# The last stage of a four-stage transformer kernel: context parts read from DRAM, normalised rows turned by a transfer, the gating product made together with half of the dense product, low rank one batch later

**Trace summary.** One profiled execution on the slowest core, in us unless ns is written; L12 is line 12 of the kernel. 1 busy time (PEld: TensorE's weight loads), 2 busy tenths in 40 slices (PEclk: granted clock), 3 DMA queues, 4 the chain that ended last, 5 costly groups with the idle time before them and its releaser, 6 DMA issues.

```text
span 1915.8 us, 36623 instructions
## 1 busy us (share of the span) xinstructions
PE 1883.7 (98%) x13646; PEld 1241.7 (65%) x13646; DVE 1162.1 (61%) x2460; ACT 735.3 (38%) x1528; POOL 723.6 (38%) x719
## 2 busy tenths in 40 slices
PE   8999999999999999999999999999999999999998
PEld 3478888886556555555655547676666676666665
DVE  5745555535777777777778864434343445556554
ACT  5421111223565565656556531111111334444441
POOL 0000000212666665666666430101010247666672
PEclk9999999999999999999999999999999999999999
DMA  7435444534323343222235353333333686566661
GB/s 240 146 104 144 127 129 126 146 118 92 72 70 72 74 101 91 68 72 70 69 79 139 96 154 113 117 108 107 109 106 107 180 276 189 189 199 214 206 209 38
DMA packets 342045, 242.83 MB, mean 127 GB/s; under 512 B 272718, under 2 KB 309582, under 8 KB 337452
## 3 DMA queue, kind: packets, MB, share of 16 engines
q1 hardware_dynamic: 314812, 228.70, 41.8%
q10 hardware_dynamic: 27120, 12.60, 2.4%
HBM read 177.01 MB, written 57.94 MB: 123 GB/s over the span
## 4 chain that ended last, share of the span: by engine, by line
PE 86%; ACT 3%; DVE 2%; DMA 2%; issue 1%; POOL 0%; SPq 0%; DVEq 0%; ACTq 0%
PE a_pr L751 14%; PE b_kv_ps L1151 9%; PE c_x_ps L1628 9%; PE b_kv_ps L1155 9%; PE d_f_ps L2070 9%; PE b_o_ps L1197 7%; PE c_t_ps L1649 7%; PE d_a_ps L1855 3%; PE a_pr L747 3%; PE b_s_ps L1170 3%; PE c_f_ps L1682 3%; PE b_s_ps L1183 2%; PE b_s_ps L1181 2%; PE d_s_ps L1823 2%; DMA t_scratch<-c_tT 1%; DVE d_y3T L2025 1%
## 5 line engine op out<-in xcount | busy, mean ns | idle before, releaser
L941 POOL TENSOR_TENSOR b_probT<-b_exp,b_probT 128x448 f16<-128x448 f32 (+2 forms) x256 | 261.7, 1034 | 272.2 <-ACT b_probT L993 270.5
L503 POOL TENSOR_TENSOR cT<-ctx_raw,cT 128x375 f16<-128x375 f32 x256 | 219.6, 889 | 99.6 <-ACT cT L498 98.6
L1155 PE MATMUL b_kv_ps<-wkv_p,cT 128*128 128x384 f16 (+1 forms) x1152 | 226.6, 325 | 0.0
L1151 PE MATMUL b_kv_ps<-cT,wkv_p 128*128 128x375 f16 x1152 | 223.0, 322 | 1.1 <-DVE b_kT L1051 1.1
L751 PE MATMUL a_pr<-a_yT,proj_q_p 128*128 128x256 f16 x2016 | 221.2, 273 | 0.0
L751 PEld LDWEIGHTS a_pr<-a_yT,proj_q_p 128*128 128x128 f16 x2016 | 197.3, 98 | 23.6
L1197 PE MATMUL b_o_ps<-b_probT,b_v 128*128 128x448 f16 (+5 forms) x768 | 186.4, 352 | 0.0
L2070 PE MATMUL d_f_ps<-wo_early,d_y3T 128*112 128x512 f16 x768 | 176.2, 383 | 0.0
L1155 PEld LDWEIGHTS b_kv_ps<-wkv_p,cT 128*128 128x128 f16 (+1 forms) x1152 | 126.1, 109 | 76.8
L991 ACT ACTIVATE b_exp<-b_s_ps 128x448 f32<-128x448 f32 (+2 forms) x256 | 139.2, 544 | 80.4 <-PE b_s_ps L1183 70.1
L1151 PEld LDWEIGHTS b_kv_ps<-cT,wkv_p 128*128 128x128 f16 x1152 | 111.9, 97 | 87.7 <-DVE b_kT L1051 1.5
(11 more groups left out here) (215 smaller groups left out, 3065.3 us busy)
## 6 DMA issues: line engine op xcount, KB each, us to landing
ctx_raw<-in_ctx_t SPq DMA_DIRECT2D x32, 1500.0 KB, 7.8
d_cn_raw<-in_ctx_nat SPq DMA_DIRECT2D x32, 512.0 KB
b_qT<-qk_scratch SPq DMA_DIRECT2D x32, 336.0 KB, 4.4
o_scratch<-b_o SPq DMA_DIRECT2D x128, 84.0 KB, 1.9
qk_scratch<-a_heads SPq DMA_DIRECT2D x70, 144.0 KB, 2.1
d_cn_raw<-in_ctx_nat SPq DMA_DIRECT2D x16, 476.0 KB
x_scratch<-c_x SPq DMA_DIRECT2D x14, 512.5 KB, 3.6
tiles_in<-in_x SPq DMA_DIRECT2D x14, 512.0 KB, 4.7
```

The lines of the kernel that those rows point to most:

```text
L503: pool.tensor_tensor(cT[:, p, 1, k, 0:S], ctx_raw[:, k, :], cT[:, p, 0, k, 0:S], ALU.subtract).then_inc(split_lo, 1)
L941: pool.tensor_tensor(pT[0:m, c, 1, :], ex[0:m, c, :], pT[0:m, c, 0, :], ALU.subtract).then_inc(p_lo, 1)
L1151: last = mm(kv_ps[:, k % 2, 0:S], wkv_p[:, w, d, k * P:(k + 1) * P], cT[:, p, u, d, 0:S], start=(r == 0), stop=(r == BLOCK - 1))
L1155: last = mm(kv_ps[0:n, k % 2, 0:KW], cT[:, p, u, d, a:a + n], wkv_p[:, w, d, KW:2 * KW], start=(r == 0), stop=(r == BLOCK - 1))
```

**Starting point.**

| what | value |
|---|---|
| time, median of 3 | 1918.98 us (1917.43 to 1920.46) |
| the profiled execution | 1917.62 us, span 1915.8 us |
| PE busy over the span | 1883.7 us (98%) |
| weight loads / DVE / ACT / POOL busy | 65% / 61% / 38% / 38% |
| granted TensorE clock, mean | 0.996 |
| 1600 to 1700 us: PE / DVE / ACT / POOL busy | 99.74 / 57.81 / 43.98 / 69.28 us |
| 1600 to 1700 us: DMA share, rate | 0.62, 198 GB/s |
| 1880 to 1916 us: PE busy | 29.61 us |

**Computes.**

```python
x = x + tanh(g_xattn[0]) * L0_xattn(layernorm(x), ctx, Wq, Wk, Wv, Wo)
x = x + tanh(g_ffn[0])   * L0_ffn(layernorm(x), scales, codes)
x = x + tanh(g_xattn[1]) * L1_xattn(layernorm(x), ctx, Wq, bq, Wk, bk)
x = x + tanh(g_ffn[1])   * L1_ffn(layernorm(x), W, b, A, B, gate_w, gate_b)

def L1_xattn(text, features, ...):            # D = 1024
    attn = softmax((text @ Wq.T + bq) @ (features @ Wk.T + bk).T / 32)
    return attn @ features

def L1_ffn(x, W, b, A, B, gate_w, gate_b):    # RANKS = (8, 16, 32, 64), TOPK = 1
    out = x @ W.T + b
    probs = softmax(x @ gate_w.T + gate_b)
    routing_weights, selected = top_k(probs, 1)
    routing_weights = routing_weights / sum(routing_weights)
    lora = stack([x @ A[:r].T @ B[:, :r].T for r in RANKS])
    return out + lora[selected] * routing_weights
```

**Change tried.** Stage b stores the two f16 parts of each transposed context batch, padded to 376 columns, in DRAM; stage d loads these and splits nothing of it. DVE's normalised rows are split in row layout by ACT and POOL and turned by a transposing DMA; only batch 0 is still turned by PE. The 1092 columns of dense and gating weights stand side by side; the first 512 are the first half, the other 580 are computed as two groups of 290, the second of which ends with the 68 gating and low-rank-input columns. In slot s PE does, for batch s-1, the second half at the end, and for batch s-2 the first half and the low rank. The bias is a row of the low-rank weights. The natural context's splitting on ACT and POOL is ordered anew.

```diff
+AG = LR + NG
+SPLIT = (D + AG - HALF) // 2
+FED = ((0, HALF), (HALF, HALF + SPLIT), (HALF + SPLIT, D))
...
+                def store_parts(sp, p, b):
+
+                    sp.wait_ge(split_lo, KD * (b + 1))
+                    sp.dma_start(c_s[bass.ds(b, 1), :, :, :, :].rearrange("b p l k s -> (b p) (l k s)"),
+                                 cT[:, p, :, :, :].rearrange("p l k s -> p (l k s)")).then_inc(parts_stored[p], 16)
...
             def scores_begun(pe, j, p, s):
-                pe.wait_ge(split_lo, KD * (s + 1 + B))
+                pe.wait_ge(parts_loaded[p], 16 * (j + 1))
...
# sync, stage d
+                    if later(s):
+                        sp.wait_ge(y3_lo, s)
+                        sp.dma_start(y3T[p].rearrange("p l k r -> p (l k) r"), y3_p.rearrange("p l c -> p (l c)"),
+                                     transpose=True).then_inc(y3_turned[p], 16)
...
# gpsimd, stage d
                     if later(s):
                         prob_trailing(pool, s)
+                    if isinstance(s, int) and s in (1, 2):
+                        natural_low(pool, s % 2, s, range(1, 3))
                     if later(s) and inside(s + 1, B):
-                        for k in range(KD):
-                            split_low(pool, 1 - p, s + 1 + B, k)
+                        natural_low(pool, 1 - p, s + 1, range(1))
                     if later(s):
                         norm3_root(pool, Q, s)
-                    if later(s) and inside(s + 1, B):
-                        pool.wait_ge(y3_ready, s + 1)
-                        natural_low(pool, 1 - p, s + 1)
+                        pool.wait_ge(y3_hi, s)
+                        if not (isinstance(s, int) and s == 1):
+                            pool.wait_ge(y3_turned[1 - p], 16 * j)
+                        pool.tensor_tensor(y3_p[:, 1, :], y3[:, :], y3_p[:, 0, :], ALU.subtract).then_inc(y3_lo, 1)
+                    if later(s) and inside(s + 1, B) and not (isinstance(s, int) and s == 1):
+                        natural_low(pool, 1 - p, s + 1, range(1, 3))
...
# tensor, stage d
+                def first_half(t, q, passes):
+
                     for n in passes:
                         a, b = PASSES[n]
                         for k in range(KD):
+                            mm(f1_ps[0:Q, 0, :], y3T[q][:, a, k, :], w1_p[:, b, k, 0:HALF],
+                               start=(n == 0 and k == 0), stop=False)
+
+                def second_half(t, q, passes):
...
+                            for i in (1, 2):
+                                c = FED[i][0]
+                                last = mm(f1_ps[0:Q, i, 0:SPLIT], y3T[q][:, a, k, :], w1_p[:, b, k, c:c + SPLIT],
+                                          start=(n == 0 and k == 0), stop=(i == 2 and n == 2 and k == KD - 1))
...
                 def slot(j, p, s):
+                    first = isinstance(s, int) and s == 1
                     if later(s):
                         scores_begun(pe, j, p, s)
-                    if inside(s - 1, B):
-                        pe.wait_ge(y3_ready, s)
...
+                    if first:
+                        pe.wait_ge(y3_ready, 1)
                         for k in range(KD):
                             last = pe.transpose(y3_ps[:, k // 4, k % 4, :], y3[:, k * P:(k + 1) * P], ident32[0:Q, 0:Q])
                         last.then_inc(y3tr, 1)
                     if later(s):
                         scores_ended(pe, p)
-                    if inside(s - 1, B):
...
-                                last = mm(ag_ps[0:Q, 0:AG], y3T[:, a, k, :], wag_p[:, b, k, :],
-                                          start=(n == 0 and k == 0), stop=(n == 2 and k == KD - 1))
-                        last.then_inc(ag_done, 1)
-                        ffn(s - 1, 0, (0, 1))
+                    if first:
...
+                        second_half(0, 0, (0, 1))
+                    if inside(s - 2, B):
+                        ending = isinstance(s, int) and s == B + 1
+                        first_half(s - 2, p, (0, 1))
+                        if not ending:
+                            low_turned(s - 2)
+                        first_half(s - 2, p, (2,))
+                        if ending:
+                            low_turned(s - 2)
                     if later(s):
...
                         probs_turned(pe, s)
-                    if inside(s - 1, B):
-                        ffn(s - 1, 0, (2,))
...
+                    if inside(s - 2, B):
+                        low_rank(s - 2)
+                    if first:
+                        second_half(0, 0, (2,))
                     if later(s):
                         attend1(pe, s)
-                    if inside(s - 1, B):
-                        ffn(s - 1, 1, (0, 1, 2))
-                        low_rank(s - 1)
+                    if inside(s - 1, B) and not first:
+                        pe.wait_ge(y3_turned[1 - p], 16 * j)
+                        second_half(s - 1, 1 - p, (0, 1, 2))
```

More of the change, by code:

```diff
@@ L896, in b_sync @@
                         load_v(0, n, n)
+                    sp.wait_ge(pad_zero, 1)
+                    for n in range(2):
+                        store_parts(sp, n, n)
                     def slot(j, p, b):
@@ L922, in slot @@
                         store(b, 1)
+                        if inside(b - 1, B) and inside(b + 1, B):
+                            store_parts(sp, 1 - p, b + 1)
                         store(b, 2)
@@ L1301, in build @@
             tx_loaded = [sem(f"d_tx_loaded{i}") for i in range(2)]
+            parts_loaded = [sem(f"d_parts_loaded{i}") for i in range(2)]
+            parts_early = sem("d_parts_early")
             def context_chunk(u):
@@ L1319, in load_piece, with load_parts @@
                                  ).then_inc(piece_loaded, 16)
+            def load_parts(sp, p, t):
+                if isinstance(t, int) and t < 2:
+                    for i in range(2):
+                        sp.wait_ge(parts_stored[i], 16 * (B // 2))
+                else:
+                    sp.wait_ge(scored1, t - 1)
+                at = slice(0, 2 * KO * P if isinstance(t, int) and t == 1 else 2 * KD * (S + 1))
+                sp.dma_start(cT[:, p, :, :, :].rearrange("p l k s -> p (l k s)")[:, at],
+                             c_s[bass.ds(t, 1), :, :, :, :].rearrange("b p l k s -> (b p) (l k s)")[:, at]
+                             ).then_inc(parts_loaded[p], 16)
             def store_piece(sp, u):
@@ L1536, in slot @@
                             act.wait_ge(wo_done, 2 * TILES)
-                            for k in range(KD):
-                                split_high(act, 1, B + 1, k)
+                            act.wait_ge(small_ready, 1)
+                            for part in range(2):
+                                act.activation(w1_p[:, part, :, D:D + AG], wag_p[:, part, :, :], ACT.Copy).then_inc(wag_in, 1)
                         if isinstance(s, int) and s == TILES:
@@ L1718, in build @@
             res = sb("d_res", [Q, 2, D], F32)
-            sb("d_gap", [Q, D + 4], F32)
-            low = sb("d_low", [Q, LR], F32)
-            low_p = sb("d_low_p", [Q, 2, P], F16)
+            b_p = sb("d_b_p", [1, 2, D], F16)
+            sb("d_gap", [Q, 4], F32)
+            low_p = sb("d_low_p", [Q, 3 * LR], F16)
+            sb("d_gap2", [Q, P - LR // 2], F32)
             lowT = sb("d_lowT", [2 * LR, 2, Q], F16)
@@ L1749, in build @@
             ptr, pT_ready = sem("d_ptr"), sem("d_pT_ready")
-            attended, x3_ready, x3b_ready = sem("d_attended"), sem("d_x3_ready"), sem("d_x3b_ready")
+            attended, x3_ready = sem("d_attended"), sem("d_x3_ready")
             y3_ready = sem("d_y3_ready")
             y3tr, y3T_hi, y3T_lo = sem("d_y3tr"), sem("d_y3T_hi"), sem("d_y3T_lo")
+            y3_hi, y3_lo = sem("d_y3_hi"), sem("d_y3_lo")
+            y3_turned = [sem(f"d_y3_turned{i}") for i in range(2)]
             ag_done, gate, gate_exp = sem("d_ag_done"), sem("d_gate"), sem("d_gate_exp")
@@ L1794, in attention_added @@
                 dve.wait_ge(x3_ready, 2 * s + 2)
[L1795 to L1800, removed]
+                norm3_measure(dve, x3[p][:, :], Q, s)
+                if isinstance(s, int) and s == 1:
+                    dve.wait_ge(y3tr, 1)
+                else:
+                    wait(dve, y3_lo, s - 1)
+                norm3_scaled(dve, y3[:, :], x3[p][:, :], Q, s).then_inc(y3_ready, 1)
             def prob_trailing(pool, s):
@@ L1853, in attend1 @@
                     for i, (a, b) in enumerate(PASSES):
+                        if h == 0 and i == 1 and not (isinstance(s, int) and s == 0):
+                            pe.wait_ge(cn_lo, 3 * s)
                         for c, (_, n) in enumerate(CH):
@@ L1880, in load_natural, with natural_high, natural_low @@
                         "b s d -> (b s) d")).then_inc(cn_loaded[p], 16)
-            def natural_high(act, p, b, count):
+            def natural_high(act, p, b, count, chunks=range(3)):
```

(138 more changed lines are left out.)

186 lines of the change are left out of this document (96 added, 90 removed).

**After the run.** Slower: a run takes 0.72% more time than it did.

The kernel got slower: 1932.99 us as the median of 5 runs (1929.51 to 1934.79) against 1918.22 us, ratio 1.0072 with a 95% interval of 1.0061 to 1.0083. The profiled execution has a span of 1928.4 us against 1915.8 us. Up to 1540 us the two traces run alike (TensorE busy 39.71 against 39.81 us between 1500 and 1540), so the extra stores of the parts in stage b cost nothing that shows. The difference arises in stage d.

A forecast was written before the change was run, and what follows sets the result against it. TensorE was taken to bound the last stage; 0.94 + 0.5 - 0.1 - 0.25, about 1.1 us a slot, counted as 0.95 or 14 us over 15 slots, with begin and end cancelling, gave 1905 us, range 1897 to 1914 us.

The forecast's parts named there:

- Only what shortens TensorE's own list counts: Last stage: TensorE, busy 99.74 of 100 us, bounds it; splitting of the context that ACT and POOL lose is off the path.
- The slot gets about 1.1 us shorter, 0.95 counted: Last stage, per slot: 0.94 + 0.5 - 0.1 - 0.25, about 1.1 us gained; 0.95 counted, 14 us over 15 slots.
- the eight f32 turns: TensorE, each slot: eight f32 turns of the normalised rows go, 0.94 us gained each slot.
- The second half with its gating products: TensorE: 290-column products at about 135 to 140 ns make it about 6.6 us instead of 7.1, 0.5 us less.
- The low rank's six products: TensorE, each slot: the low rank grows from four products to six, about 0.1 us more.
- The wait for the copied probabilities: TensorE waits while ACT copies the turned probabilities (1.05 us), covered only by the low rank's 0.9 us: about 0.25 us lost.
- The begin gains 1 us, the end loses as much: Last stage: batch 0's rows come sooner, 1 us gained; a later low rank and three closing additions lose as much.
- The way to a slower kernel: Each slot: GpSimd late to the probabilities' low part, TensorE waits 1.5 us; 22 us lost, 1927 us; chance of slower 0.09.

**Why the prediction was wrong.**

**The main cause.** The forecast was 1905 us (1897 to 1914), faster; the kernel takes 1932.99 us, slower than the 1918.22 us before. In the new order the gate's small operations on VectorE run while GpSimd makes the low parts of the normalised rows and of the next natural context. Three of them (a product over 3 columns in and out of SBUF, a scan with two inputs in SBUF, a comparison over 3 columns) don't run beside a GpSimd operation and wait for its end: medians of 1128, 1923 and 1532 ns, where they take 229, 166 and 287 ns undisturbed. That delays the low parts and the softmax behind them, and TensorE waited 20.6 us in 14 slots. With these three alone turned into one-column operations the kernel took 1904.11 us, 15 us below the 1919.11 us of the kernel before beside it; with GpSimd's two later low parts cut short instead, 1902.95 us.

The Trainium skill states this in "SBUF — State Buffer", section "SBUF: two separate sides": VectorE and GpSimd have one pair of ports in common, and an operation of VectorE in a two-port mode, or with two inputs in SBUF against a GpSimd operation that reads SBUF, holds it, or waits for it, for a whole instruction. The trace agrees for all three: in the slot at 1834 us each ends within 0.15 us of the end of a GpSimd operation. The Trainium skill's "Advanced Engine Details and Errata", section "VectorE Performance Modes", names the two-port mode's condition: source and destination in SBUF, and sizes both even, or both odd, more than one and equal. By that rule one column never qualifies, and in the run with one-column operations none took over 0.28 us.

**Only what shortens TensorE's own list counts.** This step failed. The forecast took from a TensorE that was busy 99.74 of 100 us that the other engines' chains fit, and put VectorE's gate at nothing; it cost 20.6 us of waits. The chains fitted the old order, and by little: there the weight loads of the low-rank turn already stood idle 0.28 us for the gate's last operation. The change moved both the chain and what runs beside it, and the forecast summed neither. The sign stood in the trace of before, in the duration of one operation of the gate over the 16 batches, and in one slot of the timeline:

```profile
L1995 DVE TENSOR_SCALAR d_gp<-d_gp,d_small x16: 230/896/899, 1574.1 to 1899.0; 112x4 f32<-112x4 f32 x16
```

```profile
1880.74 0.90 POOL L1805 TENSOR_TENSOR d_prob_p<-d_prob,d_prob_p 112x375 f16<-112x375 f32 x1 [1.51 <-DVE d_prob_p L1785]
1880.77 0.90 DVE L1995 TENSOR_SCALAR d_gp<-d_gp,d_small 112x4 f32<-112x4 f32 x1
...
1883.95 0.12 PEld L2117 LDWEIGHTS d_tr<-ident,d_low_p 112*128 112x128 f16 x2 [0.28 <-DVE d_low_p L2020]
```

Four columns take as long as GpSimd's 375, and end with them. The change puts GpSimd operations of 2.1 us each beside the gate, so each hindered operation could be expected to lose up to 2.1 us.

**The slot gets about 1.1 us shorter, 0.95 counted.** Right in mechanism: with one-column operations the slot fell from 21.84 to 20.74 us on average, by 1.10 us. The terms were sized less well, and their errors partly cancel. Read in place, from the start of one group to the start of the next, the eight f32 turns gave 0.77 us a slot and not 0.94, as neighbouring instructions overlap. The second half with its gating products gave 0.66 us (6.63 to 5.97) and not 0.5: a product of 290 columns costs 128 ns, not 135 to 140. The low rank's six products take 0.88 us where four took 0.78, as forecast. The wait for the copied probabilities is 0.34 us, not 0.25. This adds up to 0.99 us, and the slot of the kernel before that was forecast from, 21.68 us, became one of 20.71 us, 0.97 less.

**The begin gains 1 us, the end loses as much.** Off. Both together lost 1.6 us in the changed kernel and 1.9 us with one-column operations (3.65 us earlier at batch 2, 5.51 us longer after batch 15), where nothing was counted. The 13 slots between gave 14.3 us with one-column operations, where 14 us were counted over 15 slots. So it is in part luck that the kernel with one-column operations lies within 1 us of the forecast. In the changed kernel TensorE waited 1.19 us for the next natural context's low part, as foreseen, and 3.41 us before the scores of batch 2, which was not foreseen; it now reaches them at 1580.7 instead of 1588.5 us, while their rows are requested from DRAM at 1576 us in both. That these rows are what it waits for is argued from those times, not tried.

**The way to a slower kernel: GpSimd comes late to the probabilities' low part, 1.5 us a slot, 1927 us.** GpSimd did bear on it, but that the price was near is luck, as the path was another: its operations hold up VectorE's, and its own came late by 0.17 us only, since the softmax was late already.

**What to carry to other kernels.**

Before work moves to GpSimd, or to another time, list VectorE's small operations that will run beside it, and look for those with two inputs in SBUF or with several columns from SBUF to SBUF: each can cost a whole GpSimd operation, however small it is. In a serial chain of tiny steps, one-column forms can be faster although there are more of them: ten in place of four made the chain 2.9 us shorter. An input in PSUM can serve as well: the gate's four products of 8 to 32 columns from PSUM took 0.66 us together, with a GpSimd operation beside them and without. When a wait is moved and another of the same size appears, look for a chain that stands behind both; here its length had to be mended.

**What the hardware showed that was not expected.**

A waiting operation of VectorE is not sure of its turn between two operations of GpSimd. In two of the 16 slots the gate's product over 3 columns waited out three of them (L1992 once, L1929 twice):

```profile
1697.00 2.13 POOL L1992 TENSOR_TENSOR d_y_p<-d_y,d_y_p 112x1024 f16<-112x1024 f32 x1 [2.25 <-ACT d_y_p L2034]
...
1697.96 5.36 DVE L2066 TENSOR_SCALAR d_gp<-d_gp,d_small 112x3 f32<-112x3 f32 x1
1699.08 4.21 POOL L1929 TENSOR_TENSOR wkv_p<-d_cn_raw,wkv_p 128x1024 f16<-128x1024 f32 x2
...
1706.67 0.27 PE L2162 MATMUL d_tr<-ident,d_low_p 112*128 112x112 f16 x2 [2.49 <-DVE d_low_p L2091]
1706.78 2.63 PE L2136 MATMUL d_f_ps<-wo_early,d_y3T 128*112 128x512 f16 x8
```

It stood there before the two later ones began, and ended at 1703.32, with the last of them. The slot took 24.2 us. Not every operation from SBUF is held up: the maximum over 4 numbers in one column, a tensor reduction, took 157 to 158 ns in all 16 batches, also while GpSimd worked.

The last line also shows the clock: behind the 2.49 us wait, eight products of 512 columns span 2.63 us instead of 1.89 us, and the granted clock of 1706 to 1710 us is 0.72, that is, partly the lower of its levels (1.2 instead of 2.4 GHz). It did not fall each time. The other wait of 2.49 us was followed by products at full speed, with a granted clock of 1.00 from 1797 to 1802 us:

```profile
1798.40 0.27 PE L2162 MATMUL d_tr<-ident,d_low_p 112*128 112x112 f16 x2 [2.49 <-DVE d_low_p L2091]
1798.51 1.89 PE L2136 MATMUL d_f_ps<-wo_early,d_y3T 128*112 128x512 f16 x8
```

With the low rank's turn put 1.73 us later in TensorE's list, the waits at the two turns were 23.3 us in place of 22.3 us, most of them now at the turn of the probabilities. The granted clock was 0.95 (1700 to 1800 us) and 0.96 (1800 to 1880 us), against 0.98 and 1.00 in the changed kernel. So a kernel with such waits on TensorE can lose more than their own length; what decides when the clock falls stays open.
